# Full attention: three products per query block on two diagonal 64x64 tiles, and the row maxima turned by transposes

**Profiler page.** One profiled execution on the slowest core, in us unless ns is written; L12 is line 12 of the kernel. 1 busy time (PEld: TensorE's weight loads), 2 busy tenths in 40 slices (PEclk: granted clock), 3 DMA queues, 4 the chain that ended last, 5 costly groups with the idle time before them and its releaser, 6 DMA issues. The chain is left out here.

```text
span 5475.2 us, 137115 instructions
## 1 busy us (share of the span) xinstructions
PE 4754.3 (87%) x52928; PEld 2402.7 (44%) x52928; DVE 3685.5 (67%) x6313; ACT 2712.5 (50%) x4340; POOL 1068.2 (20%) x948
## 2 busy tenths in 40 slices
PE   8899898999888999999999998779999993224987
PEld 3677634777333444444444443334444431111333
DVE  7788637888445555555555552568888878888653
ACT  6566676666662333333333334434444472223565
POOL 0566412666110000000000000000000003332720
PEclk9999999999989999999999999879999996656999
DMA  0000000000000000000000000000000000000001
GB/s 15 6 4 4 3 2 9 4 4 4 2 2 1 1 1 1 1 1 1 1 1 1 1 1 1 2 16 0 0 0 0 0 0 2 0 0 0 2 17 47
DMA packets 2749, 22.45 MB, mean 4 GB/s; under 512 B 258, under 2 KB 1282, under 8 KB 1794
## 3 DMA queue, kind: packets, MB, share of 16 engines
q1 hardware_dynamic: 2306, 15.81, 0.8%
HBM read 9.39 MB, written 6.42 MB: 3 GB/s over the span
## 5 line engine op out<-in xcount | busy, mean ns | idle before, releaser
L998 DVE TENSOR_REDUCE att_stat<-att_P 128x1 f32<-128x448 f32 (+1 forms) x1400 | 808.2, 619 | 668.1 <-PE att_P L813 667.9
L919 ACT ACTIVATE att_probs<-att_S 128x896 f32<-128x896 f32 (+1 forms) x700 | 641.7, 917 | 1115.2 <-PE att_S L838 1115.2
L813 PE MATMUL att_P<-Y,att_zr 64*64 64x448 f32 x5488 | 695.8, 544 | 26.4 <-DVE att_stat L998 26.4
L851 PE MATMUL att_U<-att_probs,att_xt 64*64 64x448 f32 x5488 | 706.4, 537 | 0.3 <-ACT att_probs L919 0.3
L838 PE MATMUL att_S<-att_zq,Y 64*64 64x448 f32 x5488 | 691.3, 543 | 10.8 <-ACT att_probs L919 9.9
L492 POOL TENSOR_TENSOR wa_scores<-wa_scores,wa_stat 128x784 f32<-128x784 f32 x256 | 384.7, 1503 | 379.6 <-DVE wa_stat L580 379.6
L1286 PE MATMUL moe_H<-moe_ys,c_moe 64*128 64x392 f32 x2048 | 423.1, 504 | 0.0
L1295 PE MATMUL moe_O<-moe_g,c_moe 128*64 128x392 f32 x2048 | 393.3, 505 | 0.0
L813 PEld LDWEIGHTS att_P<-Y,att_zr 64*64 64x64 f32 x5488 | 243.2, 134 | 321.8 <-issue 288.4
L851 PEld LDWEIGHTS att_U<-att_probs,att_xt 64*64 64x64 f32 x5488 | 251.7, 133 | 282.5 <-issue 259.2
L1460 PE MATMUL mix_OP<-mix_mixed,c_mix 128*128 128x392 f32 x64 | 53.5, 940 | 361.9 <-DVEq L1570 361.9
(11 more groups left out here) (300 smaller groups left out, 7819.7 us busy)
## 6 DMA issues: line engine op xcount, KB each, us to landing
out<-X SPq DMA_DIRECT2D x1, 6272.0 KB, 16.2
c_rt<-in_routed SPq DMA_DIRECT2D x1, 2290.0 KB
c_moe<-in_moe SPq DMA_DIRECT2D x1, 2060.0 KB
Y<-in_patches SPq DMA_DIRECT2D x1, 1568.0 KB, 7.1
wa_kexp<-in_masks SPq DMA_DIRECT2D x1, 588.0 KB, 4.9
c_wa<-in_swin SPq DMA_DIRECT2D x2, 230.5 KB
c_base<-in_base SPq DMA_DIRECT2D x1, 456.0 KB, 3.2
wa_bias<-in_rpb SPq DMA_DIRECT2D x2, 196.0 KB
```

Source lines behind the costliest of these rows:

```text
L813: mm = pe.matmul(rate_bank(n, s)[c:c + C], zr[half(s), j % 2, m * 128 + c:m * 128 + c + C], y[half(s), j * TOK + kg * QB:j * TOK + (kg + 1 ...
L851: mm = pe.matmul(U[half(s), c // C, 0:QB], xt[c:c + C, j % 2, kt, half(s)], probs[c:c + C, k % 3, s, :], start=(kt == 0), stop=(kt == KEY_ ...
L919: act.activation(probs[0:w, k % 3, :, :], S[0:w, :, 0:QB], ACT.Exp).then_inc(exped, 1)
L998: dve.tensor_reduce(stat[0:w, i % 2, s, kg:kg + 1], rate_bank(n, s)[0:w], AX, ALU.max).then_inc(maxed, 1)
```

**Old kernel.**

| | before |
|---|---|
| device time, median of 3 | 5479.31 us (5479.12 to 5481.78) |
| the profiled execution: its time, its span | 5477.01 us, 5475.2 us |
| mean granted clock of TensorE, whole span | 0.935 |
| busy over the span: PE, DVE, ACT, POOL | 4754.3, 3685.5, 2712.5, 1068.2 us |
| attention, 2400 to 2990 us (590 us): PE busy, granted clock | 590.00 us, 1.00 |
| the same stretch: DVE, ACT, POOL busy | 338.65, 226.43, 21.60 us |
| attention's last image pair, 2990 to 3349 us (359 us): PE busy | 357.58 us |
| PE waits for ACT at `score` (L838), 1706 to 3424 us | 9.9 us in 32 waits |
| records in A of L791, L857 and L861 (128x128, 448 columns) | 56 each, two for a product |
| records in A of L825 (`turn_maxima`) | 224, eight for a block |
| records in A of L800 (`transposes`) | 100, one for a transpose |

**Reference program.**

```python
def _L0_attn_ref(inputs, Wq, Wk, Wv):
    Q = jnp.einsum('bsd,de->bse', inputs, Wq)
    K = jnp.einsum('bsd,de->bse', inputs, Wk)
    V = jnp.einsum('bsd,de->bse', inputs, Wv)
    scale = 1.0 / jnp.sqrt(jnp.asarray(d, dtype=inputs.dtype))
    scores = jnp.einsum('bqe,bke->bqk', Q, K) * scale
    attn = jax.nn.softmax(scores, axis=-1)
    return jnp.einsum('bqk,bke->bqe', attn, V)
...
h = h + _L0_attn_ref(_layernorm(h, axis=-1), L0_attn_Wq, L0_attn_Wk, L0_attn_Wv)
```

**Modification.**

`project`, `denominators` and `numerators` issue two products of 64 rows by 64 columns each, for the upper and the lower half of the partitions, in place of one of 128 by 128; the matrices and the results are the same. `turn_maxima` uses `transpose`, and reads only the rows of `negmax` whose maxima belong to the block (all 128 or 64 of them), where it read all rows of the tile.

```diff
@@ project
-                    pe.matmul(A[:, 0:QB], wz[:, :], y[:, block_cols(g)], start=True, stop=True).then_inc(z_made, 1)
+                    for s in range(2):
+                        mm = pe.matmul(A[half(s), 0:QB], wz[half(s), half(s)], y[half(s), block_cols(g)], start=True, stop=True)
+                    mm.then_inc(z_made, 1)
@@ turn_maxima
-                        w = tile_size(m)
-                        a, b = max(m * 128, q0), min(m * 128 + w, q0 + QB)
-                        mm = pe.matmul(A[:, a - q0:b - q0], negmax[0:w, (j * KEY_TILES + m) % 8, :],
-                                       base("ident", a - m * 128, b - a, 0, w), start=True, stop=True)
+                        a, b = max(m * 128, q0), min(m * 128 + tile_size(m), q0 + QB)
+                        r0, r1 = a - m * 128, b - m * 128
+                        mm = pe.transpose(A[:, a - q0:b - q0], negmax[r0:r1, (j * KEY_TILES + m) % 8, :],
+                                          base("ident", r0, r1 - r0, r0, r1))
@@ denominators
-                    pe.matmul(A[:, 0:QB], part("den"), us[:, g % 2, :], start=True, stop=True).then_inc(den_made, 1)
+                    for s in range(2):
+                        mm = pe.matmul(A[half(s), 0:QB], part("den", s * C, C, s * C, s * C + C), us[half(s), g % 2, :],
+                                       start=True, stop=True)
+                    mm.then_inc(den_made, 1)
@@ numerators
-                    pe.matmul(A[:, 0:QB], wv[:, :], us[:, g % 2, :], start=True, stop=True).then_inc(num_made, 1)
+                    for s in range(2):
+                        mm = pe.matmul(A[half(s), 0:QB], wv[half(s), half(s)], us[half(s), g % 2, :], start=True, stop=True)
+                    mm.then_inc(num_made, 1)
```

**Effect.** The kernel now needs 0.83% less time.

| | before | after |
|---|---|---|
| device time, median | 5479.83 us (5479.12 to 5482.10, 6 runs) | 5435.20 us (5431.29 to 5437.31, 6 runs) |
| ratio, 95% interval | | 0.9917 (0.9904 to 0.9930) |
| the profiled execution: its time, its span | 5477.01, 5475.2 us | 5434.94, 5433.1 us |
| busy over the span: PE, DVE, ACT, POOL | 4754.3, 3685.5, 2712.5, 1068.2 us | 4710.3, 3687.6, 2710.9, 1067.3 us |

What follows compares the result with a forecast made beforehand. TensorE was taken to bound the attention stage. 30 us from 84 products and 18 us from turning the maxima make 48 us saved: 5432 us, range 5421 to 5446, chance of faster 0.94.

Steps and rivals of the forecast that it cites:

- TensorE sets the pace, so its savings come off the end: Attention stage, 2400 to 2990 us: TensorE is busy all 590 us, so what it saves comes off the end.
- A product on the whole array costs 1.11 us in the stream, of which 0.35 us is the change to the whole array and back; two quarter products will cost 0.75 us: Small products among regular groups: 1.11 us on the whole array, about 0.35 us of it switching; 0.75 us as two quarter products.
- the next group's first product needs the same quarter: Reason for counting two diagonal quarter products, half a regular group, at a full 0.75 us.
- 84 products at 0.35 us are 30 us: Projection, denominators and numerators in 28 blocks: 0.35 us saved for each of 3 x 28 = 84 products, 30 us.
- Turning the maxima falls from 1.39 to 0.74 us, 18 us in all: `turn_maxima`: eight records at 1.39 us become four one-pass transposes at 0.74; 0.65 us saved in each of 28 blocks, 18 us.
- the half-height piece: Half-height pieces may cost or give a little; no size given.
- The strongest way to end slower: the two diagonal products run one after the other, 5494 us: 1.5 us in place of 1.11 for 84 products, +33 us, less 18 for the transposes; chance of slower 0.02.

**Why the prediction was right.**

The forecast was 5432 us, with a range of 5421 to 5446; measured were 5435.2 us, against 5479.8 before. The main cause of the gain is the shape of three small products in each block of the attention, which stand in a stream of regular groups: four products on the four 64x64 quarters of the array, 0.752 us from group to group. With these products alone on diagonal 64x64 quarters the kernel took 5445.35 us against 5480.13, and the 26 blocks between the second and the last turning of the maxima became 27.2 us shorter; the transposes alone gave 10.4 us there (5468.52 us as a whole). The sum, 37.6 us, is what both together measured over the same blocks.

*TensorE sets the pace, so its savings come off the end.* Right. PE was busy all of 590 us in the middle of the stage before, and is again after; its busy time over the program fell by 44.0 us and the time by 44.6 us. The other engines did the same work within 2.1 us. What lies behind the last turning changed by 1.4 us.

*A product on the whole array costs 1.11 us in the stream, of which 0.35 us is the change to the whole array and back; two quarter products will cost 0.75 us.* Right in the prices. The pair costs 0.75 us. When a block had only one pair it was seen as 0.52 us at its place and 0.23 us at the next whole-array product, 0.75 in all, which is a full regular group's time (0.752 us) for half the multiplications. The reason given, that the next group's first product needs the same quarter, is only half of it: records of the next group start together with the pair's, and later ones run ahead while the pair's quarters lag behind. But the next whole-array work comes later, 1.08 us from the last regular group's start instead of 0.86, and the head start is given back. How much of the 0.36 us of a whole-array product is waiting and how much weight loads that nothing hides, no run separates. That the quarter shape is what saves, and not the splitting as such, was shown by pairs of 128 rows by 64 columns: they ran side by side, but cost 1.07 us each and took 23.6 of the 27.2 us back. The Trainium skill, in "TensorEngine Tiling (Array Packing)", section Key Properties, says that changing the tiling mode drains TensorE, while tiles of one mode load weights and multiply in parallel. The traces agree in the prices: both shapes of another height (128 by 128 and 128 by 64) cost 0.32 to 0.36 us above the 0.75 us of the same columns, and the quarter pair costs nothing above it.

*84 products at 0.35 us are 30 us.* Right in its total. Two parts were not foreseen, and they cancel. The denominators had cost 1.26 us and not 1.11, because the groups ahead of them, behind the half-height last key tile of each block, lag in the same way (1.01 us from the start of `weigh` to the product where the others have 0.86). After the change this is not paid there, the denominators' pair costs 0.70 us, but the turning of the maxima, now the next whole-array work, pays 0.20 us. A block's three products and this wait went from 3.48 us (1.26, 1.11, 1.11) to 2.40 us (0.70, 0.75, 0.75, 0.20): 1.08 us, where three times 0.35 was forecast. Over the 26 blocks, the last of which have no projection, it was 1.04 us each. The 5480.13 less 5445.35, or 34.8 us, of the whole kernel hold some microseconds from outside these blocks.

*Turning the maxima falls from 1.39 to 0.74 us, 18 us in all.* The mechanism was right, the size was off: this is the term that was mis-sized. It measured 0.40 us for a block with the transposes alone, 11 us over 28 blocks, where 0.65 us and 18 us were forecast. Both ends were read from unusual cases. 1.39 us is the price in the last block of an image pair, where one tile has 64 rows and so another shape; six of seven blocks cost 1.20 or 1.25 us. And 0.74 us is that of four transposes of full height, while each block turns one half-height piece, for 0.85 us. The prediction named the half-height piece as a doubt and put no price on it. The Trainium skill's "TensorE: Matmul & The Clock Gate", part 4, PE-mode transpose, tells of about 390 ns for a 128x128 bf16 transpose by itself and about 275 ns inside a kernel. The records here are f32 and have a median of 273 ns, but they overlap: four of them cost the stream 0.74 us, change of shape included.

*The strongest way to end slower: the two diagonal products run one after the other, 5494 us.* It did not come. The two products' records start 0.16 us apart, at 2522.20 and 2522.36 us, and last 0.54 us each.

Together the terms would be 30 and 11, 41 us, at the measured 44.6 us. In the profiled runs, which differ by 42.1 us, 2.8 us lie ahead of the first turning of the maxima, around a rise of TensorE's clock from 1.2 to 2.4 GHz that came earlier after the change (a granted clock of 0.81 from 1640 to 1650 us, 0.50 before). Its cause is open. A kernel with the transposes and only the numerators on a pair had the rise later, past 1660 us, and took 91.6 us to the first turning; with the transposes alone, and the same code up to there, it was 87.4 us, and 87.3 in the kernel before. So a few microseconds of the 44.6 may be a shift of the clock and not the saved work; the closeness of 5435 to 5432 is in part luck, as the turning's 7 us too much were partly made up there. The interval of the measured ratio, 7 us to each side, is no narrower than these parts.

**What to carry to other kernels.**

Where TensorE sets the pace and its stream is made of quarter products, a small product in another shape costs more than its columns: here, in f32 among 64x64 products, 0.36 us for each change to the whole array and back, on 0.75 us of work. Cut it to the shape of its neighbours even if it fills only half the array; pieces of full height saved only 0.04 us each here. To price a piece of such a stream, take the start-to-start distance around it in several blocks, and the edge tiles' block as a case of its own.

**What the runs showed of the hardware that was not expected.**

- Quarters of the array can drift apart. Behind a pair on two quarters, regular groups last 1.14 us from first start to last end, where they lasted 0.93, at an unchanged pace of 0.75 us (in the group at 2521.37 us, and still in that at 2531.14), until whole-array work draws them together for 0.20 to 0.23 us. With the numerators' pair alone, two quarters ran 0.23 and 0.25 us behind; after the change, one ran 0.07 and one 0.23 us behind.
- Products on different quarters do not keep the order of the program in their starts: two records of `rate` start at 2523.16 us, ahead of records of the `score` before them at 2523.32. The Trainium skill's "TensorE: Matmul & The Clock Gate", part 3, What overlaps and what doesn't, says that matmuls keep strict order in start and end. For the starts of records on different quarters this trace shows otherwise; their ends are modelled in the profile and can't decide it.
- The busy time of weight loads rose by 44% (261.44 to 377.21 us of 590) with a median load of 133 ns as before and 3% more loads. It was high where the lag lasts (379.56 us with these pairs alone) and not elsewhere (257.61 us with the transposes alone, 256.13 with pairs of full height), so less overlap between loads is the likely reason. A busy time of PEld that grows need not be more work.
